# Attention tile 0 ahead of tile 1; the first two expert units in plain fp32 by tile; one tanh for both tiles' router scores

## The edit

In the attention's end, tile 0 goes ahead: VectorE forms `rden` before it masks the last block of scores, the reciprocals are spread and copied tile by tile, and the output, layer norm and transpose of tile 0 are queued before tile 1's. Three filler products (`keep_warm`) are gone. Units 0 and 1 do gate and up in plain fp32 straight from `raw` and `x1ts`, first for tile 0 (128 columns), then for tile 1, and are not split; so GpSimd and ScalarE split 21 units. The tokens are split once for both tiles, and the transposes for ScalarE fall away. Both tiles' router logits lie side by side in one PSUM bank and go through one tanh. ScalarE splits the weights of unit u + 4 after the silu of unit u, where it was u + 6 for the first six. The transposes of the routing weights come after unit 7 in TensorE's order, not after unit 6, and one more `product` comes ahead of the routing weights in VectorE's order.

```diff
-        rdtb = psum[:, 0:4, 0:DW]
+        rdtb = [psum[:, 5:7, 0:DW], psum[:, 3:5, 0:DW]]
...
         zb = bank[7][:, 2 * E:2 * E + 1]
-        numt = [bank[5 + t][:, 0:P] for t in range(TILES)]
+        numt = [bank[7][:, 0:P], bank[1][:, 0:P]]
         yb = [bank[0][:, 0:P], bank[2][:, 0:P]]
 
-        x1tb = [bank[3][:, 0:P], bank[4][:, 0:P]]
-        x1tb_act = [bank[5][:, 0:P], bank[6][:, 0:P]]
-        lgb = [bank[7][:, 0:NE], bank[2][:, 0:NE]]
+        x1tb = bank[6][:, 0:P]
+        lgb = [bank[7][:, NE * t:NE * t + NE] for t in range(TILES)]
         scb = bank[7][:, OWN:OWN + TILES * NE].rearrange("p (t e) -> p t e", t=TILES)
         rtb = bank[7][:, 0:OWN]
...
 
-            def upper_weights(u):
-
-                pool.wait_ge(s_raw[u], 16)
-                G.tensor_copy(wh[:, u % W_SLOTS, 0:width(u)], raw[:, u % RAW_SLOTS, 0:width(u)]).then_inc(s_wh0, 1)
-
             def causal_part(t, g):
 
                 pool.wait_ge(s_att_act, 2 * t + g - 1)
@@ -308,10 +303,7 @@
 
             def split_weights(u):
 
-                if u == 0:
-                    pool.wait_ge(s_wh0, 1)
-                else:
-                    pool.wait_ge(s_wh, u)
+                pool.wait_ge(s_wh, u - WIDE + 1)
                 G.tensor_tensor(wl[:, u % W_SLOTS, 0:width(u)], raw[:, u % RAW_SLOTS, 0:width(u)],
                                 wh[:, u % W_SLOTS, 0:width(u)].bitcast(f32), ALU.subtract).then_inc(s_wl, 1)
 
@@ -320,15 +312,10 @@
                 G.tensor_tensor(hlo[:, u % H_SLOTS, :], hidden(u),
                                 hhi[:, u % H_SLOTS, :].bitcast(f32), ALU.subtract).then_inc(s_hlo_pool, 1)
 
-            pool.wait_ge(s_qx, HQ - 1)
-            upper_weights(0)
-            causal_part(0, 2)
-            causal_part(0, 3)
-            split_weights(0)
-            causal_part(1, 2)
-            causal_part(1, 3)
-            split_weights(1)
-            for u in range(2, UNITS):
+            for t in range(TILES):
+                for g in (2, 3):
+                    causal_part(t, g)
+            for u in range(WIDE, UNITS):
                 split_weights(u)
                 for v in POOL_LOWER_AFTER.get(u, ()):
                     lower(v)
@@ -340,7 +327,7 @@
             def split(u):
 
                 act.wait_ge(s_raw[u], 16)
-                if u >= W_SLOTS:
+                if u >= W_SLOTS + WIDE:
                     act.wait_ge(s_u, u + 1 - W_SLOTS)
                 S.activation(wh[:, u % W_SLOTS, 0:width(u)], raw[:, u % RAW_SLOTS, 0:width(u)], ACT.Copy)\
...
@@ -393,32 +380,33 @@
 
             scores_copy(0)
             scores_copy(1)
+            S.activation(identr[:, :], ident, ACT.Copy).then_inc(s_idr, 1)
+
+            def reciprocals(t):
+                act.wait_ge(s_rdt, t + 1)
+                S.activation(rdt[:, P * t:P * t + P].rearrange("p (g l) -> p g l", g=2), rdtb[t], ACT.Copy)\
+                    .then_inc(s_rdtc, 1)
+
+            for t in range(TILES):
+                reciprocals(t)
+
+            def tokens_upper():
+                act.wait_ge(s_x1ts, TILES)
+                S.activation(x1th[:, :], x1ts[:, :], ACT.Copy).then_inc(s_x1h, 1)
+
+            def scores():
+                act.wait_ge(s_lg, TILES)
+                S.activation(scb, bank[7][:, 0:TILES * NE].rearrange("p (t e) -> p t e", t=TILES), ACT.Tanh, scale=0.5)\
+                    .then_inc(s_sig, 1)
+
             table(1, ACT.Sqrt)
-            act.wait_ge(s_rdt, 1)
-            S.activation(rdt[:, :].rearrange("p (g l) -> p g l", g=QUADS), rdtb, ACT.Copy).then_inc(s_rdtc, 1)
-            split(1)
-
-            def tokens_upper(t):
-                act.wait_ge(s_x1t_act, t + 1)
-                S.activation(x1th[:, P * t:P * t + P], x1tb_act[t], ACT.Copy).then_inc(s_x1h, 1)
-
-            def scores(t):
-                act.wait_ge(s_lg, t + 1)
-                S.activation(scb[:, t, :], lgb[t], ACT.Tanh, scale=0.5).then_inc(s_sig, 1)
-
-
+            deviation(0, 0)
             split(2)
             split(3)
-            deviation(0, 0)
-            S.activation(identr[:, :], ident, ACT.Copy).then_inc(s_idr, 1)
             deviation(0, 1)
-            split(4)
-            tokens_upper(0)
-            split(5)
-            tokens_upper(1)
             table(2, ACT.Silu)
-            scores(0)
-            scores(1)
+            tokens_upper()
+            scores()
 
             def silu(u):
                 act.wait_ge(s_g, u + 1)
@@ -439,13 +427,15 @@
 
             for u in range(6):
                 silu(u)
-                split(u + 6)
+                split(u + 4)
             silu(6)
+            split(10)
+            split(11)
+            silu(7)
             weights()
             split(12)
-            silu(7)
+            silu(8)
             split(13)
-            silu(8)
             silu(9)
             for u in range(10, UNITS):
                 if u == NATIVE + 2:
@@ -480,7 +470,7 @@
 
             def divide(t):
                 dve.wait_ge(s_numt, t + 1)
-                dve.wait_ge(s_rdtc, 1)
+                dve.wait_ge(s_rdtc, t + 1)
                 V.tensor_tensor(aot[:, t, :], numt[t], rdt[:, P * t:P * t + P], ALU.mult).then_inc(s_ao, 1)
 
...
@@ -503,17 +493,14 @@
 
             def tokens(t):
                 dve.wait_ge(s_x1t, t + 1)
-                V.tensor_copy(x1ts[:, P * t:P * t + P], x1tb[t]).then_inc(s_x1ts, 1)
-
-            def tokens_lower(t):
-                dve.wait_ge(s_x1ts, t + 1)
-                dve.wait_ge(s_x1h, t + 1)
-                own = slice(P * t, P * t + P)
-                V.tensor_tensor(x1tl[:, own], x1tb[t], x1th[:, own].bitcast(f32), ALU.subtract).then_inc(s_x1l, 1)
-
+                V.tensor_copy(x1ts[:, P * t:P * t + P], x1tb).then_inc(s_x1ts, 1)
+
+            def tokens_lower():
+                dve.wait_ge(s_x1h, 1)
+                V.tensor_tensor(x1tl[:, :], x1ts[:, :], x1th[:, :].bitcast(f32), ALU.subtract).then_inc(s_x1l, 1)
 
             def biased():
-                dve.wait_ge(s_sig, TILES)
+                dve.wait_ge(s_sig, 1)
                 V.tensor_scalar(scb, scb, 0.5, 0.5, ALU.mult, ALU.add).then_inc(s_sc, 1)
                 dve.wait_ge(s_sc, 1)
                 dve.wait_ge(s_in_router, 16)
@@ -555,25 +542,24 @@
             masked_scores(1, 0)
             dve.wait_ge(s_dent, 1)
             V.tensor_scalar(dmax[:, :], dent, 1e-6, None, ALU.max).then_inc(s_dmax, 1)
-            masked_scores(1, 1)
             dve.wait_ge(s_dmax, 1)
             V.reciprocal(rden[:, :], dmax[:, :]).then_inc(s_rden, 1)
+            masked_scores(1, 1)
             divide(0)
-            divide(1)
             dve.wait_ge(s_y, 1)
             stats(0, 0, yb[0])
             moments(0, 0)
+            divide(1)
+            deviation(0, 0)
+            normalise(0, 0, yb[0], x1s[:, 0, :], s_x1)
             dve.wait_ge(s_y, 2)
             stats(0, 1, yb[1])
             moments(0, 1)
-            deviation(0, 0)
-            normalise(0, 0, yb[0], x1s[:, 0, :], s_x1)
+            tokens(0)
             deviation(0, 1)
             normalise(0, 1, yb[1], x1s[:, 1, :], s_x1)
-            tokens(0)
-            tokens_lower(0)
             tokens(1)
-            tokens_lower(1)
+            tokens_lower()
             biased()
             best_two(0, (0, GROUPS))
             best_two(1, (0, GROUPS))
@@ -603,6 +589,7 @@
                 dve.wait_ge(s_route, n)
 
             V.memset(wt[:, :, NE:NE + 1], 1e-20).then_inc(s_gtake, 1)
+            product(0)
             dve.wait_ge(s_best, TILES * GROUPS)
             step(V.tensor_reduce(gs[:, :, :].rearrange("p t g -> p (t g)"), gsort[:, :, 0:2], AX.X, ALU.add))
             after(1)
@@ -616,27 +603,28 @@
             for t in range(TILES):
                 last = V.match_replace(gleft[:, GROUPS * t:GROUPS * t + GROUPS], gtake[:, t, :], gs[:, t, :], NONE)
             step(last)
+            product(1)
             after(4)
             step(V.scalar_tensor_tensor(masked.rearrange("p t (g e) -> p (t g) e", g=GROUPS),
                                         gleft.unsqueeze(2).to_broadcast([P, TILES * GROUPS, GE]), NONE,
                                         sfc[:, :, :], ALU.is_equal, ALU.mult))
             after(5)
             step(V.tensor_scalar(choice[:, :, :], masked, 0.0, None, ALU.add))
-            product(0)
...
+            product(2)
             after(7)
             for t in range(TILES):
                 last = V.match_replace(left[:, t, :], top[:, t, :], choice[:, t, :], NONE)
...
             weigh(2)
-            product(5)
+            product(6)
             weigh(3)
-            product(6)
+            product(7)
             weigh(4)
-            product(7)
             weigh(5)
+            product(8)
             weigh(6)
-            product(8)
             weigh(7)
             product(9)
             weigh(8)
@@ -741,13 +726,14 @@
                 .then_inc(s_cum, 1)
             scores(1)
 
-            def attended(t):
```

(117 more changed lines are left out.)

## The program it belongs to

```python
q, k = (elu(q) + 1) * scale, elu(k) + 1        # x @ W_qkv.T, 16 heads of 8
attn = einsum('bhld,bhmd->bhlm', qi, ki) * causal
num  = einsum('bhlm,bhme->bhle', attn, vi) + einsum('bhld,bhde->bhle', qi, S)
den  = attn.sum(-1) + einsum('bhld,bhd->bhl', qi, Z)
x = _layernorm(x + (num / max(den, 1e-6)) @ W_out.T)

scores = sigmoid(x @ gate_w.T)                 # 64 experts
# groups of 8 experts scored by their best two of (scores + bias); 4 groups, then 8 experts taken
rw = topk_w / sum(topk_w) * 2.5
routed = sum over experts e of rw[:, e] * ((silu(x @ Wg[e].T) * (x @ Wu[e].T)) @ Wd[e].T)
shared = (silu(x @ Sg.T) * (x @ Su.T)) @ Sd.T
x = _layernorm(x + routed + shared)
```

## The kernel as it stood

| | before |
| --- | --- |
| time, median of 2 runs | 81.08 us (81.07 to 81.08) |
| profiled execution, its own time | 81.1 us |
| span of its slowest core (core 3) | 79.5 us |
| spans of the 8 cores | 78.1 to 79.5 us |
| TensorE busy (PE) | 70.8 us, 89% |
| VectorE (DVE), ScalarE (ACT), GpSimd (POOL) busy | 50.6, 47.6, 41.9 us |

### Profiler output for the unedited kernel

One profiled execution on the slowest core, in us unless ns is written; L12 is line 12 of the kernel. 1 busy time (PEld: TensorE's weight loads), 2 busy tenths in 40 slices (PEclk: granted clock), 3 DMA queues, 4 the chain that ended last, 5 costly groups with the idle time before them and its releaser, 6 DMA issues.

```text
span 79.5 us, 1902 instructions; the slowest of 8 cores (78.1 to 79.5 us)
## 1 busy us (share of the span) xinstructions
PE 70.8 (89%) x561; PEld 63.5 (80%) x561; DVE 50.6 (64%) x132; ACT 47.6 (60%) x94; POOL 41.9 (53%) x36
## 2 busy tenths in 40 slices
PE   2994899794799999999999999999999999999900
PEld 1382495582599999999999999999999999999800
DVE  0008477437628789489956436489888888597170
ACT  0739294976892877865330665577898855585220
POOL 5000239569946589888500089757699560515000
PEclk9999999999956999999999999999999999999999
DMA  0864989999999200015676897740000000000002
GB/s 0 226 143 137 320 244 247 295 260 300 346 344 309 95 0 0 0 17 181 198 147 251 155 303 184 201 158 0 0 4 0 12 0 0 0 0 0 8 0 66
DMA packets 4474, 10.24 MB, mean 129 GB/s; under 512 B 496, under 2 KB 1520, under 8 KB 4464
## 3 DMA queue, kind: packets, MB, share of 16 engines
q1 hardware_dynamic: 4320, 10.05, 42.9%
q10 hardware_dynamic: 144, 0.07, 0.3%
HBM read 9.98 MB, written 0.13 MB: 127 GB/s over the span
## 4 chain that ended last, share of the span: by engine, by line
PE 81%; DVE 9%; issue 5%; ACT 1%; DVEq 0%; ACTq 0%
PE psum L801 17%; PE psum L802 17%; PE psum L805 17%; PE psum L844 12%; PE psum L690 3%; PE psum L717 3%; PE psum L852 2%; DVE bns L488 2%; PE psum L753 1%; PE psum L697 1%; DVE qx L538 1%; DVE rstd L496 1%; DVE yo L500 1%; PE psum L749 1%; DVE x1ts L506 1%
## 5 line engine op out<-in xcount | busy, mean ns | idle before, releaser
L315 POOL TENSOR_TENSOR wl<-raw,wh 128x512 fp32r<-128x512 f32 (+1 forms) x23 | 34.9, 1528 | 16.2 <-ACT wh L345 16.1
L801 PE MATMUL psum<-x1th,wh 128*128 128x256 f32 x92 | 28.3, 308 | 0.0
L802 PE MATMUL psum<-x1th,wl 128*128 128x256 f32 x92 | 26.6, 289 | 0.0
L805 PE MATMUL psum<-x1tl,wh 128*128 128x256 f32 x92 | 26.5, 288 | 0.0
L802 PEld LDWEIGHTS psum<-x1th,wl 128*128 128x128 f32 x92 | 18.1, 197 | 0.2
L801 PEld LDWEIGHTS psum<-x1th,wh 128*128 128x128 f32 x92 | 18.1, 197 | 0.2
L805 PEld LDWEIGHTS psum<-x1tl,wh 128*128 128x128 f32 x92 | 18.1, 196 | 0.0
L345 ACT ACTIVATE wh<-raw 128x512 fp32r<-128x512 f32 (+1 forms) x22 | 15.7, 722 | 0.0
L427 ACT ACTIVATE qx<-psum 128x512 f32<-128x512 f32 x12 | 7.2, 598 | 9.2 <-PE psum L805 9.2
L427 ACT ACTIVATE gates<-psum 128x512 f32<-128x512 f32 x11 | 6.6, 599 | 7.4 <-PE psum L805 7.0
L844 PE MATMUL psum<-att,raw 128*128 128x256 f32 x44 | 11.0, 379 | 0.0
(11 more groups left out here) (128 smaller groups left out, 100.0 us busy)
## 6 DMA issues: line engine op xcount, KB each, us to landing
raw<-w_units SPq DMA_DIRECT2D x23, 384.0 KB, 6.1
in_pre<-pre_in SPq DMA_DIRECT2D x1, 208.5 KB, 4.2
in_a<-a_in SPq DMA_DIRECT2D x1, 192.0 KB, 2.4
in_b<-b_in SPq DMA_DIRECT2D x1, 130.5 KB, 2.3
in_xpre<-x_pre_in SPq DMA_DIRECT2D x1, 128.0 KB, 3.7
in_const<-const_in SPq DMA_DIRECT2D x1, 128.0 KB, 3.7
in_router<-router_in SPq DMA_DIRECT2D x1, 128.0 KB, 4.9
out<-yo SPq DMA_DIRECT2D x1, 64.0 KB, 1.6
```

The costliest lines, as they stand in the source:

```text
L315: G.tensor_tensor(wl[:, u % W_SLOTS, 0:width(u)], raw[:, u % RAW_SLOTS, 0:width(u)], wh[:, u % W_SLOTS, 0:width(u)].bitcast(f32), ALU.subt ...
L801: mm(dst, big, hi, start=start, stop=False, skip_group_check=True)
L802: mm(dst, small, hi, start=False, stop=False, skip_group_check=True)
L805: return mm(dst, big, lo, start=False, stop=stop, skip_group_check=True)
```

## Expected

TensorE was taken to bound the kernel from unit 0 to the end. 81.1 us less 1.4 us for unit 2's earlier start and 1.4 us for the clock gave 78.3 us, or 79.7 us if a core fell; predicted 78.6 us, range 77.7 to 80.1.

## Measured

The edit saved 1.8% of the run time.

| | before | after |
| --- | --- | --- |
| median of all runs | 81.17 us (10 runs, 81.07 to 81.67) | 81.35 us (12 runs, 79.68 to 81.80) |
| ratio, 95% interval | | 0.9822 (0.9781 to 0.9862) |
| profiled execution, its own time | 81.1 us | 81.37 us |
| spans of its cores | 78.1 to 79.5 us | 77.7 to 79.7 us |

The ratio rests on the runs of after in which no core lost its clock (79.68 and 79.92 us); in the other 11 of 13 recorded runs at least one core did, and they took 81.2 to 81.8 us, as long as the kernel before. Of 8 x 13 spans of after, 29 are of 79.4 us or more. In the profiled execution of the kernel before three cores (3, 4 and 7) had lost their clock as well, and none of its 10 runs took less than 81.07 us. So 0.982 sets executions of after in which every core kept its clock against executions of before in which, as far as the record shows, some core had lost it.

A forecast was written before the change was run, and what follows sets the result against it.

The forecast's parts named there:

- The sum: Whole kernel: 81.1 us less 1.4 us for unit 2's earlier start and 1.4 us for the kept clock gives 78.3 us.
- What bounds the kernel: TensorE, without a pause from unit 0's start at 21.79 us to the end; unit 2's start and the clock count.
- The wait of 0.3 us for the routing weights: Behind unit 2: perhaps 0.3 us of the gain lost, as VectorE forms two more unit products before the weights are ready.
- Unit 0 starts near 18.9 us: Attention's end: table load ends near 16.8 us; tile 0's root, normalising, transpose and copy take about 2 us more.
- The load: Square root's table load before tile 0's layer norm: 1.28 us, behind the copies of the reciprocals, ending near 16.8 us.
- Plain products, 0.22 us each, with transpose and logits 4.0 us: Units 0 and 1: 16 plain fp32 products take 3.5 us, 0.7 us more than before; transpose and logits 0.5 us.
- Likelier than not that no core falls to half clock: TensorE's layer norm gaps: the change takes most away, so every core probably keeps its clock, worth 1.4 us.
- the two cases: Whole kernel: 78.3 us if no core falls to half clock, 79.7 us if one still does.
- The rival: Units 0 and 1: without fillers the clock falls earlier, over plain products, and GpSimd comes late; 81.2 us, no separate chance given.

## Afterwards

### Why the prediction was right in the time, and wrong in two of its steps

The main cause of the measured outcome is TensorE's granted clock, not the work that was moved: in the profiled execution three of eight cores had half the clock for about 3.5 us and ended at 79.5 to 79.7 us, the others ended at 77.7 to 77.9 us, and the time is that of the slowest core. The prediction was 78.6 us, 77.7 to 80.1 us; the ratio 0.982 on 81.1 us gives 79.7 us. That lies in the range, but it holds for 2 of 13 executions only, those in which no core lost its clock; the median of all runs, 81.35 us, lies outside. The sum took 1.4 us off for the clock and 1.4 us for the change. In those two executions the clock brought 1.0 to 1.4 us (the lead of undisturbed cores before over the slowest one), the change 0.3 to 0.4 us. So the hit is partly luck, and two of the steps behind it missed.

- **What bounds the kernel: right.** TensorE works without a pause from the first expert product to the end, and what counts is when unit 2 starts, at which clock. On one core at full clock it started at 24.52 us before and at 24.24 us after, and the span went from 78.1 to 77.7 us. (Unit 0 began at 21.61 us before; the 21.79 us of the prediction is where the chain of waits takes it up.) The wait of 0.3 us for the routing weights, a term of the forecast, didn't come: from unit 7 to unit 8 it took 2.56 us, as the same work took before (2.55 us). Instead a wait of 0.17 us that the kernel before had in unit 4, for VectorE, was gone.
- **"Unit 0 starts near 18.9 us": wrong, it was 20.1 to 20.5 us.** The step is the 2 us put between the end of the square root's table load and the first product of unit 0: it took 3.4 us. The load, said to end near 16.8 us, ended at 16.9 us, but what follows was packed too tightly. On one core tile 0's statistics were done only at 17.2 us, as its output product came late; the reciprocal of its deviation stood on VectorE behind tile 1's division (17.74 to 18.03 us); and the copy of its transposed tokens began at 19.76 us, behind tile 1's statistics, which waited for tile 1's output product, though the transpose had started at 18.76 us. Moving the copy ahead of those statistics (and tile 1's transpose behind more products) started the products at 19.69 us, but TensorE then waited 0.54 us for tile 1 and unit 2 started no earlier.
- **"Plain products, 0.22 us each, with transpose and logits 4.0 us": right.** They took 4.1 us. The 1.5 us of earlier start were paid back with 1.2 us of these, so unit 2 gained 0.28 us and not 1.7 us. The plain products are still what saves the new order: with both units split again, and the wait filled so that the clock stays up, unit 2 started at 25.36 us instead of 24.40 us, which is 0.5 to 0.8 us later than on the undisturbed cores of the kernel before. The dependencies in the program explain it: split products need both tiles' tokens, copied, rounded and subtracted; plain ones need one tile's copy.
- **"Likelier than not that no core falls to half clock": wrong.** At least one of eight did in 11 of 13 runs, and then the kernel took 81.2 to 81.8 us, no less than before; without, it took 79.7 and 79.9 us. The change did not take TensorE's wait away: it put one of 1.25 us in place of shorter ones (1.01, 0.17 and 0.26 us) with a filler between. The forecasts for the two cases, 78.3 and 79.7 us, were 1.4 to 1.6 and 1.5 to 2.1 us low. Most of that is the miss of unit 0's start: unit 2 was said to begin near 22.9 us and began at 24.2 to 24.4 us.
- **The rival, the clock falls earlier, on the plain products, and GpSimd comes late, 81.2 us: the time came true in 11 of 13 executions, by one half of its mechanism.** In the profiled execution the half clock covered the stretch from 21 to 24 us of one core, and this core ended 1.8 to 2.0 us after its undisturbed neighbours; before, a core that fell ended 0.8 to 1.4 us after them. At half clock unit 2 began at 26.22 us after the change and at 26.05 us before, so a fallen core keeps nothing of the gain. GpSimd was never late: from unit 2 to unit 7 the units followed each other every 1.4 to 1.5 us.

That it is the wait that lets the clock fall was tested from both sides. With fillers in the waits (products on idle data whose result is not used) none of the eight cores of the profiled execution fell to half, in the kernel after (six fillers added) and in the kernel before (eight added) alike. Over all executions of the kernel before on that chip, among cores 0 to 3, 25 of 76 spans bore the mark of the half clock without the added fillers (79.1 us or more at a mean clock of 0.98) and 1 of 44 with them. With the two units split again, where TensorE waited 1.73 us, all eight cores fell, four of them for 6 to 7 us, and the kernel took 84.7 us (ratio 1.038), with a later stretch at a clock of 0.81 on six cores as part of it; the same kernel with nine fillers lost none to half clock and took 82.6 us on another chip, where the kernel before took 83.0 us. The Trainium skill, "TensorE: Matmul & The Clock Gate", section "What's actually happening", says that "the default state is throttled, and activity releases the throttle", at 1.2 and 2.4 GHz. The traces agree in the two levels, 0.50 and 1.00, and in a fall after TensorE had little to do.

That the change itself is worth little was shown with the kernel before: with fillers alone it ran at 0.992 of its time (0.988 to 0.997), 80.95 against 81.78 us, and its undisturbed cores ended at 78.2 us (median), against 77.9 us for those of the filled kernel after on the same chip. In the result the medians were 78.3 us before and 77.9 us after. So the change brings 0.3 to 0.4 us at full clock. On another chip, before and after were the same, 0.995 (0.988 to 1.002).

That small gain can be lost again. With fillers in both, the kernel after took 81.82 us and the kernel before 80.95 us on the same chip. There at least two of cores 0 to 3 ended at 79.7 us or later in all 10 executions of the one, and in none of 11 of the other; in the profiled execution of the kernel after it was a granted clock of 0.81 for 15 us that did it. Whether the change itself brings this second loss on was not tested.

Open: why a core of after falls to half clock in one execution and not in the next, with the same wait; and what brings the second loss, described below, and decides its length.

### What to carry to other kernels

When work is made to start earlier on the bounding engine, add up everything that this engine does up to the next fixed mark, and look at when that mark moves, not at the start. On in-order engines trace each step of the favoured tile through every queue: a copy queued behind the other tile's statistics began 1.0 us after the transpose that it needed had started. Look at all cores and at the granted clock before giving a saving to the change, and compare undisturbed cores with undisturbed cores.

### What the runs showed of the hardware

- After a thin stretch of 1 to 2 us TensorE's granted clock was 0.50 (1.2 GHz) for about 3.5 us on some cores of the same program and not on others: 3 of 8 before, 3 of 8 after, and 8 of 8 where the last wait was 1.73 us, there for up to 7 us. By 3.5 us of it a core came to unit 2 later by 1.5 us before and 1.6 us after.
- Products on idle data in the wait cost nothing (in the kernel after unit 2 started at 24.40 us with and 24.43 us without them on core 3, at 24.42 and 24.43 us on core 4), and kept the clock at 1.00 there.
- There is a third level. On two chips the clock was 0.81 of full speed from 28 to 36 us on, for 6 to 10 us (spans of about 79.1 us) or 13 to 15 us (about 80.2 us). With the kernel after filled, six of eight cores had it on one of these chips, and no gain in time was left. The kernel before, filled, showed it on four cores, for 6 to 7 us. It is no effect of the fillers alone: the kernel after without them had it on all eight cores of the other chip.
- The Trainium skill, "TensorE: Matmul & The Clock Gate", section "Seeing it yourself", tells of a peak-current limiter that takes a whole die to 13/16 of the clock under dense matmuls of three or more of its cores. The level agrees, 0.81. That it holds for a whole die doesn't: in the filled kernel after, cores 0 and 1 had it from 33 to 48 us while cores 2 and 3 of their die stayed at 1.00; and it ended at 48 us while TensorE was still fully busy.
